# A depthwise convolution in f32 matmuls instead of three products of rounded parts

## The diff under test

Each convolution block is one product of f32 operands in place of three of rounded ones. The transposed chunk is copied out of its bank once, as f32: by VectorE for the first image, and by VectorE and ScalarE in turn for the second. The tent table stays in f32 and is not split. The output windows lose the two columns of margin, so a block at the image's edge reaches over 13 columns instead of 14. The list that says which engine adds the exponentials is written in another way, with the same values (VectorE from step 84 of 96 on).

```diff
-PITCH = IMG + 2
+PITCH = IMG
...
 def reach_x(h):
-    left, right = max(h * BLOCK_X - PAD, -1), min((h + 1) * BLOCK_X + PAD, IMG + 1)
-    return left + 1, right + 1
+    return max(h * BLOCK_X - PAD, 0), min((h + 1) * BLOCK_X + PAD, IMG)
...
+def z_on_act(b, c):
+    return b > 0 and c % 2 > 0
...
-        return [("turn", b, c), ("turn_hi", b, c), ("turn_lo", b, c)]
+        return [("turn", b, c), ("turn_out", b, c)]
...
-        tent_hi = sb("tent_hi", [P, REACH_Y, REACH_X], F32R)
-        tent_lo = sb("tent_lo", [P, REACH_Y, REACH_X], F32R)
+        tent = sb("tent", [P, REACH_Y, REACH_X])[:]
...
-                    for n, (zp, tp) in enumerate(((z_hi, tent_hi), (z_lo, tent_hi), (z_hi, tent_lo))):
-                        mm = pe.matmul(part, zp[:, slot, h, :], tp[:, ys_in, xs_in], start=(first and h == 0 and n == 0),
-                                       stop=(last and h == ACROSS - 1 and n == 2), skip_group_check=True)
+                    mm = pe.matmul(part, z[:, slot, h, :], tent[:, ys_in, xs_in], start=(first and h == 0),
+                                   stop=(last and h == ACROSS - 1), skip_group_check=True)
...
-            def turn_chunk(b, c):
+            def turn_out(b, c):
+                if not z_on_act(b, c):
+                    return
                 act.wait_ge(turned, b * CHUNKS + c + 1)
-                act.copy(z_hi[:, c % Z_RING],
-                         side[BANK["turn", b, c]][:].rearrange("q (h c) -> q h c", c=P)).then_inc(z_hi_ready, 1)
+                act.copy(z[:, c % Z_RING], side[BANK["turn", b, c]][:].rearrange("q (h c) -> q h c", c=P)).then_inc(z_ready[1], 1)
...
-                link(dve.tensor_copy(tent_hi[:], tent), tent_step, 10)
-                dve.tensor_tensor(tent_lo[:], tent, tent_hi[:].bitcast(F32), ALU.subtract).then_inc(tent_step, 1)
...
-            def turn_chunk(b, c):
-                dve.wait_ge(z_hi_ready, b * CHUNKS + c + 1)
-                dve.tensor_tensor(z_lo[:, c % Z_RING], side[BANK["turn", b, c]][:].rearrange("q (h c) -> q h c", c=P),
-                                  z_hi[:, c % Z_RING].bitcast(F32), ALU.subtract).then_inc(z_lo_ready, 1)
+            def turn_out(b, c):
+                if z_on_act(b, c):
+                    return
+                dve.wait_ge(turned, b * CHUNKS + c + 1)
...
+                dve.tensor_copy(z[:, c % Z_RING], side[BANK["turn", b, c]][:].rearrange("q (h c) -> q h c", c=P)).then_inc(z_ready[0], 1)
```

More of the change, by code:

```diff
@@ L33 @@
 SUM_RING = 1
+ADDS_ON_DVE = (0,) * 21 + (2,) * 3
 PV_LAG = 2
@@ L78, in reach_x, with z_count @@
 def reach_x(h):
-    left, right = max(h * BLOCK_X - PAD, -1), min((h + 1) * BLOCK_X + PAD, IMG + 1)
-    return left + 1, right + 1
+    return max(h * BLOCK_X - PAD, 0), min((h + 1) * BLOCK_X + PAD, IMG)
 def window_of(row):
     return next(w for w, window in enumerate(WINDOWS) if row in window[2])
+def z_on_act(b, c):
+    return b > 0 and c % 2 > 0
+def z_count(b, c):
+    return sum(z_on_act(b, c) == z_on_act(n // CHUNKS, n % CHUNKS) for n in range(CHUNKS * b + c + 1))
 def window_bank(b, ct, w):
@@ L350, in woven @@
                 at_act = max(at_act, at_pe) + ACT_COST[job[0]] if job[0] in ACT_COST else at_act
-                at_dve = max(at_dve, at_pe, at_act if job[0] in ("qk_lo", "turn_lo") else 0) + DVE_COST[job[0]] if job[0] in DVE_COST else at_dve
-                if job[0] in ("qk_lo", "turn_lo", "proj_out"):
+                at_dve = max(at_dve, at_pe, at_act if job[0] in ("qk_lo",) else 0) + DVE_COST[job[0]] if job[0] in DVE_COST else at_dve
+                if job[0] in ("qk_lo", "turn_out", "proj_out"):
                     side_before, side_free = side_free, at_dve + .12
@@ L444 @@
 PE_COST = {"qk": .7, "v": .55, "proj": .72, "pv": .98, "den": .98, "turn": .5, "conv": 1.25, "max_rows": .2, "gn": .2}
-ACT_COST = {"qk_hi": .5, "v_out": .4, "copy_acc": .5, "copy_den": .5, "turn_hi": .5, "weigh": 1, "norm_x": .5, "xn_hi": .5,
+ACT_COST = {"qk_hi": .5, "v_out": .4, "copy_acc": .5, "copy_den": .5, "weigh": 1, "norm_x": .5, "xn_hi": .5,
             "attn_hi": .5}
-DVE_COST = {"qk_lo": .6, "proj_out": .7, "stats": .6, "turn_lo": .6, "outputs": .6, "invert": .25}
-READ_BY = {"qk_hi": "qk", "v_out": "v", "proj_out": "proj", "turn_hi": "turn"}
+DVE_COST = {"qk_lo": .6, "proj_out": .7, "stats": .6, "turn_out": .6, "outputs": .6, "invert": .25}
+READ_BY = {"qk_hi": "qk", "v_out": "v", "proj_out": "proj", "turn_out": "turn"}
 READ_LAG = 0.2
@@ L538, in pool_adds @@
         return 0
-    return HG // ADD_HEADS if u < DVE_ADDS_FROM else 0
+    return HG // ADD_HEADS - ADDS_ON_DVE[u // HG]
 def dve_adds(u):
     return 0 if u in DEN_FIRST else HG // ADD_HEADS - pool_adds(u)
-DVE_ADDS_FROM = LAST - STEPS + 4
 POOL_ADDS = [sum(pool_adds(t) for t in range(u)) for u in range(LAST + 1)]
@@ L640, in build @@
         stages = [stage, zw[:].rearrange("c r h y p x -> c (r h y p x)").rearrange("c (a n) -> c a n", a=2).bitcast(F32R)]
-        z_hi = stage[:].rearrange("q a n -> q (a n)")[:, 0:Z_RING * ACROSS * P].rearrange(
-            "q (r h c) -> q r h c", r=Z_RING, c=P)
+        z = stage[:].rearrange("q a n -> q (a n)")[:, 0:Z_RING * ACROSS * P].rearrange(
+            "q (r h c) -> q r h c", r=Z_RING, c=P).bitcast(F32)
         raw = probs[:].rearrange("p r j q -> p (r j q)")
@@ L646, in build @@
         scratch = probsum[:].rearrange("p r j q -> p (r j q)")
-        tent_size = REACH_Y * REACH_X
-        tent = scratch[:, 0:tent_size].rearrange("c (y x) -> c y x", x=REACH_X)
-        tmp_x, tmp_y, rinv = [scratch[:, tent_size + at:tent_size + at + width]
+        tmp_x, tmp_y, rinv = [scratch[:, at:at + width]
                               for at, width in ((0, REACH_X), (REACH_X, REACH_Y), (REACH_X + REACH_Y, 1))]
@@ L653, in build @@
                 y_first[:].rearrange("p t n -> p (t n)")[:, 0:HG * QN].rearrange("p (j q) -> p j q", j=HG)]
-        z_lo = sb("z_lo", [P, Z_RING, ACROSS, P], F32R)
+        attn_home = sb("attn_home", [P, GROUPS, 2, 2 * P], F32R)
         halfmax = sb("halfmax", [P, QC, HG * MT, 2])
-        attn_first = (z_lo[:].rearrange("p r y c -> p (r y c)").rearrange("p (g h n) -> p g h n", g=GROUPS, h=2),
+        attn_first = (attn_home[:],
                       w_lo[:, :, 0:2 * C].rearrange("p t (h o) -> p t h o", h=2)[:, :, :, 0:2 * P])
@@ L741, in build @@
         act_weighed = sem("act_weighed")
-        z_hi_ready = sem("z_hi_ready")
-        z_lo_ready = sem("z_lo_ready")
+        z_ready = [sem("z_by_dve"), sem("z_by_act")]
         conv_full = sem("conv_full")
@@ L845, in wait_read @@
             else:
-                pe.wait_ge(z_lo_ready, CHUNKS * n + i + 1)
+                pe.wait_ge(z_ready[z_on_act(n, i)], z_count(n, i))
         def window_rows(bank):
@@ L1069, in conv @@
                 if b == 0 and c == 0:
-                    pe.wait_ge(tent_step, 11)
-                pe.wait_ge(z_lo_ready, b * CHUNKS + c + 1)
+                    pe.wait_ge(tent_step, 9)
+                pe.wait_ge(z_ready[z_on_act(b, c)], z_count(b, c))
                 ct, row = c * CHUNK_ROWS // IMG, c * CHUNK_ROWS % IMG
@@ L1081, in conv @@
                     left, right = reach_x(h)
-                    xs_in = slice(left - 1 - h * BLOCK_X + PAD, right - 1 - h * BLOCK_X + PAD)
+                    xs_in = slice(left - h * BLOCK_X + PAD, right - h * BLOCK_X + PAD)
                     part = out_rows[:, lo - top:end - top, left:right]
-                    for n, (zp, tp) in enumerate(((z_hi, tent_hi), (z_lo, tent_hi), (z_hi, tent_lo))):
-                        mm = pe.matmul(part, zp[:, slot, h, :], tp[:, ys_in, xs_in], start=(first and h == 0 and n == 0),
-                                       stop=(last and h == ACROSS - 1 and n == 2), skip_group_check=True)
+                    mm = pe.matmul(part, z[:, slot, h, :], tent[:, ys_in, xs_in], start=(first and h == 0),
+                                   stop=(last and h == ACROSS - 1), skip_group_check=True)
                 if last:
@@ L1271, in copy_den @@
                 act.copy(rden[:], acc_d[:]).then_inc(den_copied, 1)
-            def turn_chunk(b, c):
+            def turn_out(b, c):
+                if not z_on_act(b, c):
+                    return
                 act.wait_ge(turned, b * CHUNKS + c + 1)
-                if b == 0 and c == 0:
-                    for j in range(HG):
-                        act.wait_ge(packed[j], PACKED * ALL)
-                act.copy(z_hi[:, c % Z_RING],
-                         side[BANK["turn", b, c]][:].rearrange("q (h c) -> q h c", c=P)).then_inc(z_hi_ready, 1)
+                act.copy(z[:, c % Z_RING], side[BANK["turn", b, c]][:].rearrange("q (h c) -> q h c", c=P)).then_inc(z_ready[1], 1)
             def split_proj():
@@ L1303, in _ @@
                      "v_out": values, "qk_hi": qk_hi, "scores": scores, "copy_acc": copy_acc, "copy_den": copy_den,
-                     "turn_hi": turn_chunk, "pack": pack}
+                     "turn_out": turn_out, "pack": pack}
```

(20 more changed lines are left out.)

## What the kernel has to compute

```python
x = x + attention(_gn(x), qkv_w, proj_w, proj_b)      # 12 heads of 32

def _L1_conv_ref(x, weight_coord, radius, weights):
    diff = weight_coord[:, :, None, :] - kernel_coord.T[None, None, :, :]
    ...
    d = jax.nn.relu(1.0 - jnp.abs(diff).sum(axis=2) / radius)      # 4 tents of 11 x 11
    kernels = jnp.matmul(weights, d.reshape(1, N_POINTS, K * K)).reshape(PLANES, K, K)
    ...
    return lax.conv_general_dilated(x, kernels[:, None, :, :], window_strides=(1, 1),
                                    padding=[(5, 5), (5, 5)], feature_group_count=PLANES)

x = x + _L1_conv_ref(_gn(x), weight_coord, radius, weights)
```

## The kernel as it stood

| what | value |
|---|---|
| time, median of 3 runs | 558.36 us (558.29 to 559.88) |
| the profiled execution's own time | 563.64 us |
| its span, slowest core | 561.7 us (cores 550.6 to 561.7) |
| PE busy | 536.5 us (96%) |
| PEld busy | 353.3 us (63%) |
| DVE, ACT, POOL busy | 381.7, 335.4, 374.7 us |
| convolution products (L1085), share of the chain in 425 to 562 us | PE side 28.1%, PE acc_d 6.8% |
| transposes for it (L1064), share of the same | side 7.8%, score_t 5.7% |

### One profiled run, no edit

One profiled execution on the slowest core, in us unless ns is written; L12 is line 12 of the kernel. 1 busy time (PEld: TensorE's weight loads), 2 busy tenths in 40 slices (PEclk: granted clock), 3 DMA queues, 4 the chain that ended last, 5 costly groups with the idle time before them and its releaser, 6 DMA issues.

```text
span 561.7 us, 8972 instructions; the slowest of 8 cores (550.6 to 561.7 us)
## 1 busy us (share of the span) xinstructions
PE 536.5 (96%) x3118; PEld 353.3 (63%) x3118; DVE 381.7 (68%) x641; ACT 335.4 (60%) x643; POOL 374.7 (67%) x298
## 2 busy tenths in 40 slices
PE   5989699999999999999999999999999999999997
PEld 5877455554456545656766565444446777678997
DVE  4589587577657767655578587776665868674664
ACT  2711265577756665655745655666678888506772
POOL 5510096778989677468898969677799757316550
PEclk8899799999999999999999999999999999997999
DMA  8281264003800055003073002530000010400010
GB/s 231 62 192 32 77 160 103 1 21 79 187 20 2 20 120 126 2 2 132 8 164 75 2 20 58 114 77 2 19 2 21 1 40 21 151 1 37 39 40 39
DMA packets 20885, 35.12 MB, mean 63 GB/s; under 512 B 7208, under 2 KB 9576, under 8 KB 20840
## 3 DMA queue, kind: packets, MB, share of 16 engines
q1 hardware_dynamic: 20696, 34.15, 23.5%
q10 hardware_dynamic: 144, 0.39, 0.3%
HBM read 12.23 MB, written 3.24 MB: 28 GB/s over the span
## 4 chain that ended last, share of the span: by engine, by line
PE 78%; DVE 6%; DMA 4%; issue 3%; SPq 3%; POOL 3%; ACT 2%; ACTq 0%; POOLq 0%
PE score_t L1007 16%; PE side L982 15%; PE acc_o L1022 14%; PE side L970 7%; PE side L1085 7%; PE acc_d L1036 5%; DVE halfmax L1505 4%; SPq L907 3%; PE side L1120 3%; PE side L953 2%; PE side L1064 2%; PE acc_d L1085 2%; PE score_t L1064 1%; POOL zw L1335 1%; DMA y_first<-in_x 1%
## 5 line engine op out<-in xcount | busy, mean ns | idle before, releaser
L1505 DVE TENSOR_REDUCE halfmax<-side 128x1 f32<-128x512 f32 x370 | 235.7, 682 | 110.1 <-PE side L982 109.8
L1250 ACT ACTIVATE probs<-score_t 128x512 f32<-128x512 f32 x384 | 215.8, 598 | 118.9 <-PE score_t L1007 108.8
L776 POOL TENSOR_TENSOR probsum<-probs 128x1024 f32<-128x1024 f32 x46 | 108.8, 2386 | 101.1 <-ACT probs L1250 64.0
L1007 PE MATMUL score_t<-qp,kp 97*128 97x512 f32 x384 | 159.1, 422 | 8.3 <-DMA qp<-maxrow 4.3
L982 PE MATMUL side<-kp,qp 96*128 96x512 f32 x370 | 148.5, 426 | 3.0 <-DMA qp<-stage 1.6
L982 PEld LDWEIGHTS side<-kp,qp 96*128 96x128 f32 x370 | 70.4, 191 | 55.4 <-issue 21.4
L1007 PEld LDWEIGHTS score_t<-qp,kp 97*128 97x128 f32 x384 | 72.9, 191 | 45.5 <-ACT probs L1250 25.0
L776 POOL TENSOR_TENSOR probsum<-probsum,probs 128x1024 f32<-128x1024 f32 x40 | 94.5, 2391 | 0.0
L1022 PE MATMUL acc_o<-probs,v 128*32 128x512 f32 x768 | 92.3, 598 | 0.0
L1022 PEld LDWEIGHTS acc_o<-probs,v 128*32 128x32 f32 x768 | 20.0, 109 | 43.8 <-issue 33.9
L1085 PE MATMUL side<-tent_hi,stage 128*128 128x252 f32 (+5 forms) x144 | 41.7, 290 | 0.0
(11 more groups left out here) (175 smaller groups left out, 791.4 us busy)
## 6 DMA issues: line engine op xcount, KB each, us to landing
qp<-stage SPq DMA_DIRECT2D x72, 128.0 KB, 2.4
kp<-zw SPq DMA_DIRECT2D x69, 128.0 KB, 2.4
rden<-den_rows SPq DMA_DIRECT2D x11, 256.0 KB
attn<-in_x SPq DMA_DIRECT2D x4, 512.0 KB, 5.8
y_first<-in_x SPq DMA_DIRECT2D x6, 256.0 KB, 5.2
y_first<-in_x SPq DMA_DIRECT2D x3, 512.0 KB, 5.4
out_y<-y_first SPq DMA_DIRECT2D x3, 512.0 KB, 2.6
v<-in_x SPq DMA_DIRECT2D x3, 512.0 KB, 4.8
```

Of the source, the lines that this page charges most:

```text
L776: e.tensor_tensor(total, before, probs[:, u % PROB_RING, heads, :], ALU.add).then_inc(done, 1)
L1007: pe.matmul(score_t[k % 2][:], kp[0:3 * D + 1, s, j, t * P:(t + 1) * P], qp[0:3 * D + 1, s, qc, j, :], start=True, stop=True).then_inc(st_ ...
L1250: act.activation(probs[:, u % PROB_RING, j, :], score_t[k % 2][:], ACT.Exp, scale=SCALE).then_inc(exp_done, 1)
L1505: dve.tensor_reduce(halfmax[:, half, col, keys:keys + 1], side[BANK["smax", a, k]][:], AX.X, ALU.max).then_inc(smax_read, 1)
```

## Timing with the edit

About level: a run takes 0.37% less time than it did.

The changed kernel takes 556.75 us (median of 20 runs) against 558.82 us for the kernel before (20 runs): ratio 0.9963, 95% interval 0.9945 to 0.9981. That is about 2.1 us less, with an interval of 1.1 to 3.1 us.

What follows compares the result with a forecast made beforehand. The prediction took TensorE to bound the kernel where the change acts. It summed 558.4 us + 0.4 us for the products - 1.3 us for the single copy = 557.5 us, range 550 to 563.5 us.

Steps and rivals of the forecast that it cites:

- starting value of 558.4 us: Time of the whole kernel before the change, to which the forecast added 0.4 us and from which it took 1.3 us.
- The price of the product: Convolution on TensorE: four f32 products a chunk take 1.50, 1.40 and 0.99 us, against 1.36, 1.34 and 1.30 before.
- The net effect: Convolution products over 24, 12 and 12 chunks: 3.4 and 0.7 us more, 3.7 us less, about 0.4 us longer.
- Why short chunks were dear before: Convolution on TensorE: rounded products come about 0.113 us apart at either width, paced by weight loads and not columns.
- The gain from the copies: Transposed chunks: copy and subtraction become one copy, on the path only where TensorE waits; 1.3 us less.
- one stall at 423 us: TensorE's wait where a cast and then a subtraction stand in the chain; the claimed place of the 1.3 us gain.
- The lighter ScalarE is off the path: Claim that ScalarE's reduced work, like the tent's two lost operations, is off the path; no term in the sum.
- The slower rival: Convolution on TensorE: each f32 record loses 15 to 20 ns, 384 records about 4 us more, 562 us; chance of slower 0.34.

## Afterwards

### Why the prediction was right in its range and wrong in a place

The forecast was 557.5 us in a range of 550 to 563.5, and 556.75 us was measured. That the two are only 0.75 us apart is partly luck: against its starting value of 558.4 us the forecast was 0.9 us faster, and the measured difference is 2.1 us (1.1 to 3.1).

- **The main cause of the 2.1 us.** A transposed chunk now leaves its bank by one copy instead of a ScalarE cast and then a VectorE subtraction, and TensorE's waits at two tight places end earlier: the projection takes 12.2 us instead of 13.1, and the stretch from the second normalisation to the second image's third window 9.3 us instead of 10.3. With the old cast and subtraction and the new product, the kernel took 0.9998 of the time before (0.9968 to 1.0028). With the one copy and three rounded products of the old size (the rounding remainder left out) it took 0.9972 (0.9948 to 0.9995), and from a landmark at 350 us to the last product 196.4 us, within 0.1 us of the whole change, against 198.0 us before. With the one copy back in ScalarE's queue, and no subtraction behind it, the same stretch took 196.6 us, so what counts is the lost step, with what it sets free, and not the engine that makes the copy.
- **The price of the product: right.** The forecast counted two cycles per column in each of an f32 product's two records and 7 ns of loss for each record: 1.50, 1.40 and 0.99 us for chunks of 14, 13 and 9 rows. The trace has 1.50, 1.40 and 0.99 us. The 7 ns are an average: records of 252 columns start 0.213 us apart, about 3 ns over their columns, edge records of 182 columns 0.165 us, about 13 ns over. The Trainium skill's page "FP8 and Floating Point Precision" (section TensorE Precision Notes) says that true FP32 takes four passes through the array; two records of two cycles per column agree with it. The net effect was put at +0.4 us and came out as 0.0 us beside the one copy (196.4 against 196.4 us) and +0.6 us beside the old cast and subtraction (198.6 against 198.0 us).
- **Why short chunks were dear before: right.** Twelve rounded products of a 9-row chunk (126 and 162 columns) took 1.30 us and twelve of a 14-row chunk (196 and 252 columns) 1.36 us, 0.11 us each, so their columns did not pace them. That the weight loads did is inferred; no run changed them. By the formula of the Trainium skill's page "TensorE: Matmul & The Clock Gate" (section LDWEIGHTS (loading the stationary operand)), columns over 1.2, a load of 128 columns is an estimated 107 ns, and the trace's spacing of 0.11 us fits it. A 9-row chunk therefore saves 0.31 us, which pays for the 0.14 us that each 14-row chunk costs.
- **The gain from the copies: mis-sized and misplaced.** It was put at 1.3 us and measured 1.6 us with the old products and 2.2 us with the new. The forecast took it from one stall at 423 us, beside the attention, and named no other wait. There the wait stayed 0.5 us long with a new cause, because the copy stands behind the maxima in VectorE's queue, and the stage gained nothing (124.0 against 123.9 us). The gain came some 70 to 90 us later, at two other waits: in the projection, where reciprocals, division, casts and projection follow one another, and at the second image's first chunk.
- **"The lighter ScalarE is off the path": right by the trace.** With all copies put back on ScalarE the same stretch took 196.6 us, 0.2 more than the change.
- **The slower rival did not occur.** It took 15 to 20 ns of loss for each f32 record; a chunk of eight records with 868 columns takes 1.50 us against 1.447 by its columns, so about 7 ns.
- **What is not shown.** The full-clock cores give 1.6 us, the timed runs 2.1 us with an interval that holds both. The rest may be the granted clock, which fell on more cores of the kernel before (last section); no run here separates it. The two causes of the earlier bank in the projection, the missing subtraction and the earlier start of the reciprocals, were not run apart.

### What to carry to other kernels

Price an f32 product against its rounded parts block by block: here three rounded parts took 0.33 to 0.34 us whatever their width, and the two records of an f32 product two cycles a column each, so narrow blocks gained and wide ones lost. When a handoff between engines loses a step, look for the gain where a serial chain ends in the buffer's next user, and not at the stall that is easiest to see: in an in-order queue that stall may only change its cause. Compare stages from a common landmark on cores at full clock; here they agreed within 0.1 us, where the interval of the timed runs was 1 us to either side.

### What the runs showed of the hardware

**The granted clock fell less often with f32 products.** After the second normalisation, over 498 to 515 us, the mean granted clock was 1.00 on all eight cores of the changed kernel, and 0.80 to 0.90 on seven of eight cores with the one copy and rounded products; at its lowest it was 0.50, the 1.2 GHz level. Where it fell, TensorE had just been busy 3.47 of 4.60 us; in the changed kernel it had been busy 2.51 of 3.50 us, then 2.40 of 2.40 and 1.72 of 3.00 us, and the clock stayed at 2.4 GHz. With one copy and rounded products a fall cost 197.8 - 196.4 = 1.4 us; in the kernel before, where it fell on two of eight cores, 0.6 us. f32 products do not rule it out: it fell on one core with the old cast and subtraction beside the f32 product (199.8 against 198.6 us from the landmark) and on one with all copies on ScalarE (198.1 against 196.6 us). Over the timed runs that the ratios use, a core's mean clock was 0.990 or less in 109 of 216 cases with the kernel before, in 56 of 80 with one copy and rounded products, and in 7 of 88 (old cast and subtraction), 0 of 88 (edges of 14) and 1 of 40 (copies on ScalarE) with the three f32 variants run beside them; with the changed kernel itself, run at another time, in 2 of 144. That the kind of product decides it is what the counts suggest; how is left open.

**The loss sits in the edge blocks.** An f32 record of 252 columns, 18 in a row, took about 3 ns more than two cycles a column, one of 182 columns, 13 in a row, about 13 ns more. It is not the number of columns: records of 162, again 18 in a row, start 0.14 us apart, where their columns make 0.135. One column fewer in each edge block saved 0.03 us of a 14-row chunk, that is 7 ns for each of its four edge records, where 14 columns at two cycles make 12 ns. Why is open.
